# A quantised layer inside a six-layer decoder kernel: rounding on turned rows, the weights' part on ScalarE, the scales through memory, and every large step in two halves

## The chip, the cores and the metric

The kernel runs as one program on one core of a Trainium2 chip. The metric is device microseconds for one execution of the whole program, the median of a few runs; each profile is of one execution, with a time of its own. TensorE is called PE, VectorE DVE, ScalarE ACT, GpSimd POOL and SyncE SP, as in the profile.

## The reference, cut to what matters

The program is a decoder of two blocks (six layers, each followed by a layer norm) over `x` of 4 x 256 x 256. Only the second layer is touched. It treats each of the 4 batches as an expert, with `fside` (256 x 256 per batch) as the first weight and `ctx` (256 x 128 per batch) as the second:

```
def _smooth_quant_linear(x, w):
    amax_x = jnp.max(jnp.abs(x), axis=0)
    amax_w = jnp.max(jnp.abs(w), axis=0)
    s = jnp.sqrt(jnp.maximum(amax_x, EPS) / jnp.maximum(amax_w, EPS))
    s = jnp.maximum(s, EPS)
    xs = x / s
    ws = w * s
    x_scale = jnp.maximum(jnp.max(jnp.abs(xs), axis=-1, keepdims=True), EPS) / QMAX
    w_scale = jnp.maximum(jnp.max(jnp.abs(ws), axis=-1, keepdims=True), EPS) / QMAX
    x_q = jnp.clip(jnp.round(xs / x_scale), -QMAX, QMAX)
    w_q = jnp.clip(jnp.round(ws / w_scale), -QMAX, QMAX)
    return x_q @ w_q.T * x_scale * w_scale.T

def _expert_forward(xe, guw, dw):
    h = _smooth_quant_linear(xe, guw)
    gate, up = jnp.split(h, 2, axis=-1)
    a = jax.nn.silu(gate) * up
    return _smooth_quant_linear(a, dw)

x = _layernorm(x + _L0_xattn_ref(x, fside, ctx), axis=-1)
```

So there are two quantised products in a row. Each needs two kinds of maxima: over the tokens, one per feature, for `s`; then over the features, one per token (or per weight row), for the scales.

## The kernel before

The six layers run one after the other. Each is a program block of its own: the engines run their own lists of instructions, wait for each other by semaphores, and meet at a barrier at the block's end. Ahead of each layer stands a block of `layer_norm`, in which DVE normalises `x_res` by tiles, PE turns the tiles and ACT copies them into `xT`, features on the partitions. SP loads the layer's weights during that block (here `wT`, the first weight, and `ctxT`, the second, both with features on the partitions).

`quant_layer` runs the loop `lin` twice, once for each quantised product. `V` is the activation and `W` the weight, both with the contracted features on the 128 partitions and 1024 tokens or weight rows along the partition; the first product has two such chunks of features (`KT` = 2, 2048 numbers per partition), the second has one (1024 numbers). In each pass:

- DVE takes the maxima over the tokens (line 1194), ACT the root (1288), and DVE scales `V` into `vs` and `W` into `ws` (1201, 1202).
- PE turns `vs` and `ws` into PSUM by 128 x 128 tiles (1259), so that tokens and weight rows stand on the partitions, and DVE takes their maxima over the features there (1207). From them come the scales `sc` (1209) and their reciprocals `rsc` (1210), one number per partition and tile.
- The rounding is done on the unturned `vs` and `ws`, where the scale of a token runs along the partition. So the scales are spread: DVE writes them onto diagonals (1212, 1214), and PE multiplies a matrix of ones by these (1266), which puts each scale in every partition. DVE multiplies by them (1221), adds and caps a number that makes float32 round to integers (1222), and caps and subtracts it again into bf16 (1223).
- PE multiplies the bf16 integers (1273 in the first pass, 1278 in the second), all batches ahead of one signal `product`. DVE multiplies the products by both scales (1231, 1239), one of which is the spread one that ACT has copied into `row` (1290). In the first pass ACT's Silu (1293) and DVE's product (1236) give `a`, the activation of the second pass. In the second pass DVE writes `mix`, and POOL adds its eight tiles to `x_res` (1246).

The order on each engine is the order of the code. A wait stands in front of an instruction and holds all that is behind it on its engine.

Elsewhere in the program, two pieces of code do things like those that the change brings. The next layer stores routing weights in DRAM and loads rows of them into many partitions at once (lines 1358 and 1365), and the first layer multiplies with an operand read in steps of 16 numbers (line 985, by the `over` of line 975):

```
975	over = lambda ap: ap.rearrange("p c d -> p d c").unsqueeze(1).to_broadcast([P, s, s, s])
985	ins = dve.tensor_tensor(m(n), rows(x(n)), over(blk_u[:, second(n), second(n)]), ALU.mult)
1358	sp.dma_start(weight[n % 2][rows, :], comb_rows[expert].rearrange("t a n -> (t a n)")
1359	             .partition_broadcast(rows.stop - rows.start)).then_inc(weight_loaded[n % 2], 16)
1365	sp.dma_start(comb_rows[:, :, a, :], comb_t[a * 32:a * 32 + E, :, :]).then_inc(comb_stored, 16)
733	done = act.activation(v[q][:, tile, :, :].rearrange("p h n -> p (h n)"),
734	                      ps[:, j, (tile % 2) * D:(tile % 2 + 1) * D], ACT.Copy,
735	                      scale=rk_inv[:, tile:tile + 1])
```

## Time and profile before

| what | value |
|---|---|
| median of 3 runs | 1970.52 us (1970.38, 1970.52, 1976.68) |
| the profiled execution's own time | 1975.4 us |
| its span, from the first to the last instruction | 1973.6 us |
| PE busy | 1834.4 us (93%) |
| DVE busy | 1281.2 us (65%) |
| ACT busy | 1002.5 us (51%) |
| POOL busy | 147.6 us (7%) |
| first instruction of the layer's own block, to the end of its last | 1180.71 to 1247.30 us |

The shares are means over six layers. The layer in question is 3.4% of the span, and what a change in it is worth is read from that stretch.

### The profile page before, as it was taken

The numbers are of one execution on the slowest core, as the hardware profiler recorded it, in microseconds if no ns is written. First come the engines' busy times: TensorE is split into PE (matmuls) and PEld (weight loads), VectorE is DVE, ScalarE is ACT, GpSimd is POOL, SyncE is SP. The second block draws the span as 40 slices with busy tenths as digits, with TensorE's granted clock in tenths as the row PEclk, the third lists the DMA queues.
The fourth block names the chain that finished last, engine by engine and source line by source line (L and its number), as shares of the span: only waits on it lengthen the run. The fifth ranks groups of instructions, "written<-read, shape, count | busy, mean of one in ns | idle before, by whom it ended". The sixth has DMA issues, their size and how long they took to land. (4 is left out here: it accounts for less than half of the span.)

```text
span 1973.6 us, 29532 instructions
## 1 busy us (share of the span) xinstructions
PE 1834.4 (93%) x9972; PEld 1329.4 (67%) x9972; DVE 1281.2 (65%) x3325; ACT 1002.5 (51%) x2341; POOL 147.6 (7%) x125
## 2 busy tenths in 40 slices
PE   6899999999999999999999874899999999999897
PEld 3678768777776876877787662455555566776654
DVE  5788888788877878888888758422223544454535
ACT  5667776676666767667767441211111344444411
POOL 1011011101101101110110100100000000000000
PEclk8899999999999999999999886899999999999999
DMA  2101110110111011011011100032232000000010
GB/s 88 33 12 28 40 28 16 35 38 14 27 39 29 15 36 40 7 33 40 15 27 26 22 33 0 26 92 80 89 93 78 27 27 27 13 14 12 20 40 29
DMA packets 134867, 68.45 MB, mean 35 GB/s; under 512 B 108720, under 2 KB 117424, under 8 KB 134448
## 3 DMA queue, kind: packets, MB, share of 16 engines
q1 hardware_dynamic: 134704, 66.45, 13.2%
q8 instruction: 81, 1.33, 0.3%
q14 instruction: 82, 0.67, 0.1%
HBM read 59.01 MB, written 7.41 MB: 34 GB/s over the span
## 5 line engine op out<-in xcount | busy, mean ns | idle before, releaser
L440 PE MATMUL ps<-xT,w_in 128*128 128x512 f32 x512 | 227.3, 602 | 15.1 <-DMA w_in<-in_w_in 7.1
L440 PEld LDWEIGHTS ps<-xT,w_in 128*128 128x128 f32 x512 | 97.7, 193 | 135.1 <-issue 126.9
L1383 PE MATMUL ps<-xT,m_w 128*128 128x512 f32 x400 | 181.4, 596 | 1.1 <-PEq L108 1.1
L922 DVE SCALAR_TENSOR_TENSOR conv<-raw,conv_cur,conv 128x1020 f32<-128x1020 f32 (+2 forms) x96 | 121.8, 1283 | 46.4 <-ACT conv L699 44.1
L1420 ACT ACTIVATE m_sg<-ps 128x512 f32<-128x512 f32 x50 | 29.9, 597 | 220.7 <-PE ps L1383 220.7
L1463 DVE TENSOR_TENSOR m_mid<-ps,m_weight 128x512 f32<-128x512 f32 x44 | 30.4, 692 | 165.4 <-PE ps L1383 165.4
L922 DVE SCALAR_TENSOR_TENSOR vT<-raw,conv_cur,vT 128x1020 f32<-128x1020 f32 (+2 forms) x96 | 135.2, 1409 | 2.3
L1383 PEld LDWEIGHTS ps<-xT,m_w 128*128 128x128 f32 x400 | 76.5, 192 | 76.4 <-issue 73.9
L466 PE MATMUL ps<-w_z,xT 128*128 128x256 f32 x512 | 126.5, 380 | 0.0
L594 PE MATMUL ps<-w_out,E 128*128 128x256 f32 x512 | 115.9, 380 | 0.0
L466 PEld LDWEIGHTS ps<-w_z,xT 128*128 128x128 f32 x512 | 96.4, 191 | 19.6 <-issue 7.7
L1834 ACT ACTIVATE x_pT<-ps 128x512 f32<-128x512 f32 x64 | 38.2, 597 | 134.0 <-PE ps L1747 134.0
L594 PEld LDWEIGHTS ps<-w_out,E 128*128 128x128 f32 x512 | 95.2, 191 | 11.7
L696 ACT ACTIVATE raw<-ps 128x1024 f32<-128x1024 f32 x64 | 65.0, 1016 | 70.7 <-PE ps L440 36.9
L1391 PEld LDWEIGHTS ps<-m_w,m_hid 128*128 128x128 f32 x400 | 75.9, 190 | 31.4 <-issue 23.4
L1391 PE MATMUL ps<-m_w,m_hid 128*128 128x256 f32 x400 | 94.4, 379 | 0.0
L1046 DVE STREAM_TRANSPOSE UT<-U 32x128 f32<-32x128 f32 x256 | 76.7, 300 | 21.2 <-ACT U L763 18.6
L956 DVE SCALAR_TENSOR_TENSOR Bm<-ps,c_neg,E 128x128 f32<-128x128 f32 x256 | 77.4, 344 | 16.1 <-PE ps L507 11.7
L1869 DVE COPY x_oT<-ps 128x512 f32<-128x512 f32 x32 | 22.1, 692 | 97.0 <-PE ps L1757 97.0
L662 POOL TENSOR_TENSOR conv<-out_x,z_silu 128x256 f32<-128x256 f32 x64 | 59.1, 955 | 327.8 <-DVE out_x L1071 327.8
L1862 DVE CUSTOM_DVE_ANT_0 x_hidden<-ps,x_hide 128x256 f32<-128x256 f32 x128 | 48.9, 420 | 47.8 <-PE ps L1739 47.8
L1757 PE MATMUL ps<-x_pT,x_ctxN 128*128 128x256 f32 x256 | 71.3, 401 | 4.5 <-DVE x_res L1874 2.7
(291 smaller groups left out, 4007.6 us busy)
## 6 DMA issues: line engine op xcount, KB each, us to landing
m_w<-in_m_w SPq DMA_DIRECT2D x25, 384.0 KB, 3.3
w_in<-in_w_in SPq DMA_DIRECT2D x16, 512.0 KB, 4.6
m_weight<-m_comb_rows SPq DMA_DIRECT2D x20, 256.0 KB, 4.2
x_w<-in_x_w SPq DMA_DIRECT2D x8, 640.0 KB, 3.8
w_z<-in_w_in SPq DMA_DIRECT2D x16, 256.0 KB, 3.2
w_out<-in_w_out SPq DMA_DIRECT2D x16, 256.0 KB, 2.9
d_blocks_out<-blk_uu SPq DMA_DIRECT2D x16, 256.0 KB, 2.9
f_raw<-in_f_w SPq DMA_DIRECT2D x8, 384.0 KB, 3.0
```

Of the source, the lines that this page charges most:

```text
L440: done = pe.matmul(ps[:, 2 * (ct % 2) + h, :], w_in[:, c, ct * P:(ct + 1) * P], k.xT[:, c, h * 512:(h + 1) * 512], start=c == 0, stop=c == ...
L466: done = pe.matmul(ps[:, tile // 2, (tile % 2) * D:(tile % 2 + 1) * D], k.xT[:, c, tile * P:(tile + 1) * P], w_z[:, c, :], start=c == 0, s ...
L594: done = pe.matmul(ps[:, 4 + b, c * D:(c + 1) * D], osT[:, h, tile * P:(tile + 1) * P], w_out[:, h, :], start=h == 0, stop=h == GQA - 1)
L662: pool.tensor_tensor(os[:, 2 * b + 1, :, :], out_x[:, b, :, :], zs[q][:, 2 * b + 1, :, :], ALU.mult)\
L696: act.activation(raw[:, ct, :], region(ct % 2), ACT.Copy).then_inc(raw_done, 1)
L922: ins = dve.scalar_tensor_tensor(to, src, conv_cur[:, w:w + 1], to, ALU.mult, ALU.add)
L956: dve.scalar_tensor_tensor(Bm[:, unit(b, h, c), :], part(b, 0), c_neg[q][:, 2 * b + c, h:h + 1], E[:, b, h, c, :], ALU.mult, ALU.mult)
L1046: done = dve.transpose(UTs[n + 1][col:col + w, own_u, to:to + w], U[row:row + w, own_u, col:col + w])
L1383: done = pe.matmul(ps[:, 4 + 2 * half + m, :], w_gu[q][:, m, c, :], k.xT[:, c, half * HALF:(half + 1) * HALF], start=c == 0, stop=c == KT - 1)
L1391: done = pe.matmul(ps[:, tile // 2, (tile % 2) * D:(tile % 2 + 1) * D], hid[:, half, j * P:(j + 1) * P], w_down[q], start=isinstance(n, in ...
L1757: done = pe.matmul(ps[:, 4 + b % 2, h * S:(h + 1) * S], ctxN[:, 2 * b + j, :], pT[:, n % 2, j, :], start=j == 0, stop=j == 1)
L1862: done = dve.tensor_tensor_reduce(out=hidden[:, n % 2, c, :], in0=ps[:, n % 2, c * S:(c + 1) * S], in1=hide[:, n // GQA, :], scale=1.0, sc ...
```

## The change

The rounding moves to the turned rows. There the scale of a token is one number per partition, so nothing has to be spread for it: DVE multiplies the turned `V` in PSUM by `rsc` into `vr`, adds and caps; PE turns `vr` back (`turn_back`); DVE caps and subtracts into `vq` (`quantise_v`). The weights go the same way in `wr`, with ACT's multiply-and-add into `wr`, DVE's two caps (`limit_w`), PE's turn and ACT's subtraction into `wq`. ACT also scales `W` into `ws`, by eight (four) instructions, in place of DVE.

The one scale that has still to be spread goes through memory: SP stores `sc[:, lin, :]` (8 numbers per partition) in DRAM and loads the 1024 numbers back into all 128 partitions. They arrive in the order partition, tile; ACT copies them into the order tile, partition (`copy_row`), reading in steps of 8 numbers. The diagonals and the matmuls with ones are gone.

All large steps are in two halves of four tiles (two batches), each with its own signal: scaling, turning, maxima, rounding, products, gating, Silu. The maxima of the first weight move into the layer norm's block ahead, behind the last normalising instruction of DVE. In the second pass, DVE adds the last four tiles of `mix` to `x_res` in one instruction, and POOL the first four.

```diff
+        def weight_maxima(dve):
+            dve.wait_ge(w_loaded, 16)
+            dve.tensor_reduce(amax[:, 1, 0:KT * B], wT[:].rearrange("p c b s -> p (c b) s"), AX.X, ALU.max, apply_absolute_value=True)
+            dve.memset(shift[:, 0:1], ROUND)
+            dve.memset(shift[:, 1:2], -ROUND)
-        layer_norm(k, load_first, clear=k.delta_sems)
+        layer_norm(k, load_first, clear=k.delta_sems, then=weight_maxima)
+        @block.sync
+        def _(sp):
+            for lin in range(2):
+                sp.wait_ge(sc_ready, lin + 1)
+                sp.dma_start(scales_dram[lin], sc[:, lin, :]).then_inc(row_stored, 16)
+                sp.wait_ge(row_stored, 16 * lin + 16)
+                sp.dma_start(rows[lin][:], scales_dram[lin].rearrange("p t -> (p t)").partition_broadcast(P)).then_inc(row_loaded, 16)
         @block.vector
-                dve.tensor_tensor(slabs(ws[:])[:, 0:n, :], W[lin], col(s, 0), ALU.mult).then_inc(scaled, 1)
-                for q in range(2):
-                    dve.tensor_tensor(diag[:, q, :, :], ...).then_inc(diag_ready, 1)
-                dve.tensor_tensor(diag_sc[:], ...).then_inc(diag_ready, 1)
-                for q, (src, dst) in enumerate(((vs, vq), (ws, wq))):
-                    dve.wait_ge(rows_ready, 3 * lin + q + 1)
-                    steps.done(dve, dve.tensor_tensor(flat(src), flat(src), r.unsqueeze(1).to_broadcast([P, kt, B * S]), ALU.mult))
-                    steps.done(dve, dve.tensor_scalar(flat(src), flat(src), ROUND, ROUND + QMAX, ALU.add, ALU.min))
-                    dve.tensor_scalar(flat(dst), flat(src), ROUND - QMAX, ROUND, ALU.max, ALU.subtract).then_inc(quantised, 1)
+                def limit_w(h):
+                    dve.wait_ge(w_shifted, 2 * lin + h + 1)
+                    dve.tensor_scalar(own_half(wr, h, kt), own_half(wr, h, kt), ROUND + QMAX, ROUND - QMAX, ALU.min, ALU.max)\
+                        .then_inc(w_limited, 1)
+                def quantise_v(h):
+                    dve.wait_ge(v_back, 2 * lin + h + 1)
+                    dve.tensor_scalar(vq[:, 0:kt, h * HB:(h + 1) * HB, :].rearrange("p c b s -> p c (b s)"),
+                                      by_chunk(half_of(0, h, kt), kt), ROUND - QMAX, ROUND, ALU.max, ALU.subtract)\
+                        .then_inc(v_quantised, 1)
+                for h in range(2):
+                    steps.done(dve, dve.tensor_tensor(by_row(own_half(vr, h, kt), kt), by_row(half_of(0, h, kt), kt),
+                                                      rsc[:, 0, h * HT:(h + 1) * HT].unsqueeze(2).to_broadcast([P, HT, kt * P]),
+                                                      ALU.mult))
+                    dve.tensor_scalar(own_half(vr, h, kt), own_half(vr, h, kt), ROUND, ROUND + QMAX, ALU.add, ALU.min)\
+                        .then_inc(v_limited, 1)
+                limit_w(0)
+                quantise_v(0)
+                limit_w(1)
+                quantise_v(1)
...
+                    dve.wait_ge(mixed, NT)
+                    own_t = slice(NT - TAIL, NT)
+                    dve.tensor_tensor(k.x_res[:, own_t, :], k.x_res[:, own_t, :], mix[:, own_t, :], ALU.add)
         @block.gpsimd
-            for t in range(NT):
+            for t in range(NT - TAIL):
         @block.tensor
-                    for h in range(2):
-                        done = pe.matmul(ps[:, bank + h, :], k.c(C_ONE), d[:, 4 * h:4 * h + 4, :], start=True, stop=True)
+                for q, src, limited, sem in ((0, vr, v_limited, v_back), (1, wr, w_limited, w_back)):
+                    for h in range(2):
+                        pe.wait_ge(limited, 2 * lin + h + 1)
+                        turn_back(q, src, kt, h, sem)
+                for h in range(2):
+                    pe.wait_ge(v_quantised, 2 * lin + h + 1)
+                    pe.wait_ge(w_quantised, 2 * lin + h + 1)
...
         @block.scalar
+            def copy_row(lin):
+                act.wait_ge(row_loaded, 16 * lin + 16)
+                act.activation(row[lin][:], rows[lin][:].rearrange("q (p t) -> q t p", t=NT), ACT.Copy).then_inc(row_copied, 1)
+                            done = act.activation(ws[:, c, b, :], W[lin][:, c, b, :], ACT.Copy, scale=s[:, 0, c * B + b:c * B + b + 1])
+                        done = act.activation(own_half(wr, h, kt)[:, at], half_of(1, h, kt)[:, at], ACT.Identity,
+                                              bias=shift[:, 0:1], scale=rsc[:, 1, h * HT + t:h * HT + t + 1])
+                if lin == 0:
+                    copy_row(0)
+                for h in range(2):
+                    act.wait_ge(w_back, 2 * lin + h + 1)
+                    act.activation(wq[:, 0:kt, h * HB:(h + 1) * HB, :].rearrange("p c b s -> p c (b s)"),
+                                   by_chunk(half_of(1, h, kt), kt), ACT.Identity, bias=shift[:, 1:2]).then_inc(w_quantised, 1)
+                if lin == 1:
+                    copy_row(1)
```

On DVE, in the first pass, this stands from the scales to the maxima of the second weight before (a row is line, operation, what it writes and reads, and the sizes per partition):

```order
L1209 TENSOR_SCALAR q_sc<-q_top 128x16 [waits vector_step]
L1210 RECIPROCAL q_rsc<-q_sc 128x16 [waits vector_step]
L1212 TENSOR_TENSOR q_diag<-const,q_rsc 128x1024 [waits vector_step]
L1212 TENSOR_TENSOR q_diag<-const,q_rsc 128x1024
L1214 TENSOR_TENSOR q_diag_sc<-const,q_sc 128x1024
L1221 TENSOR_TENSOR q_vs<-q_vs,ps 128x2048 [waits q_rows_ready]
L1222 TENSOR_SCALAR q_vs<-q_vs 128x2048 [waits vector_step]
L1223 TENSOR_SCALAR q_vq<-q_vs 128x2048 [waits vector_step]
L1221 TENSOR_TENSOR q_ws<-q_ws,ps 128x2048 [waits q_rows_ready]
L1222 TENSOR_SCALAR q_ws<-q_ws 128x2048 [waits vector_step]
L1223 TENSOR_SCALAR q_wq<-q_ws 128x2048 [waits vector_step]
L1225 TENSOR_REDUCE q_amax<-ctxT 128x4
```

And at the same place now, with the changed kernel's own line numbers:

```order
L1257 TENSOR_SCALAR q_sc<-q_top 128x16 [waits vector_step]
L1259 RECIPROCAL q_rsc<-q_sc 128x16 [waits q_sc_ready]
L1274 TENSOR_TENSOR q_vr<-ps,q_rsc 128x1024 [waits q_rsc_ready]
L1277 TENSOR_SCALAR q_vr<-q_vr 128x1024 [waits vector_step]
L1274 TENSOR_TENSOR q_vr<-ps,q_rsc 128x1024
L1277 TENSOR_SCALAR q_vr<-q_vr 128x1024 [waits vector_step]
L1264 TENSOR_SCALAR q_wr<-q_wr 128x1024 [waits q_w_shifted]
L1269 TENSOR_SCALAR q_vq<-ps 128x2x512 [waits q_v_back]
L1264 TENSOR_SCALAR q_wr<-q_wr 128x1024 [waits q_w_shifted]
L1269 TENSOR_SCALAR q_vq<-ps 128x2x512 [waits q_v_back]
L1284 TENSOR_REDUCE q_amax<-ctxT 128x4
```

The diagonals and the weights' multiplication are gone from DVE, all steps have half their size, and the last one of each half reads PSUM.

On ACT, from the root of the first pass to that of the second, there stood:

```order
L1288 ACTIVATE q_root<-q_ratio 128x8 [waits q_ratio_ready]
L1290 ACTIVATE q_row<-ps 128x1024 [waits q_rows_ready]
L1293 ACT_TABLE_LOAD
L1293 ACTIVATE q_sg<-q_gate 128x1024 [waits q_gated]
L1288 ACT_TABLE_LOAD
```

And now:

```order
L1371 ACTIVATE q_root<-q_ratio 128x8 [waits q_ratio_ready]
L1376 ACTIVATE q_ws<-q_wT,q_s 128x256 [waits q_s_ready]
L1376 ACTIVATE q_ws<-q_wT,q_s 128x256 x7
L1382 ACTIVATE q_wr<-ps,q_shift,q_rsc 128x256 [waits q_rsc_ready]
L1382 ACTIVATE q_wr<-ps,q_shift,q_rsc 128x256 x7
L1365 ACTIVATE q_row_by_tile<-q_row 128x1024 [waits q_row_loaded]
L1389 ACTIVATE q_wq<-ps,q_shift 128x2x512 [waits q_w_back] x2
L1396 ACT_TABLE_LOAD
L1396 ACTIVATE q_sg<-q_gate 128x512 [waits q_gated] x2
L1371 ACT_TABLE_LOAD
```

The copy of the loaded scales stands ahead of the two instructions that make `wq`, and so its wait for the DMA holds them. In the second pass it stands behind them.

## Rows read from the trace of the kernel before

**Rows 1.** The page, its first line.

```profile
span 1973.6 us, 29532 instructions
```

**Rows 2.** DVE in order of time: start, us, line, operation, count, [idle before <- releaser].

```profile
1176.74 2.68 DVE L129 TENSOR_SCALAR x_res<-x_res,ln_mv,ln_rstd 128x256 f32<-128x256 f32 x8
...
1180.71 2.29 DVE L1188 TENSOR_REDUCE q_amax<-q_wT 128x8 f32<-128x2048 f32 x1 [1.29 <-PEq L108]
1182.92 2.28 DVE L1194 TENSOR_REDUCE q_amax<-xT 128x8 f32<-128x2048 f32 x1
...
1186.56 2.29 DVE L1201 TENSOR_TENSOR q_vs<-xT,q_rs 128x2048 f32<-128x2048 f32 x1
...
1192.48 4.49 DVE L1207 TENSOR_REDUCE q_top<-ps 128x8 f32<-128x2048 f32 x2 [1.43 <-PE ps L1259]
1197.01 0.17 DVE L1209 TENSOR_SCALAR q_sc<-q_top 128x16 f32<-128x16 f32 x1
...
1202.43 2.29 DVE L1221 TENSOR_TENSOR q_vs<-q_vs,ps 128x2048 f32<-128x2048 f32 x1 [1.43 <-PE ps L1266]
...
1215.71 1.66 DVE L1231 SCALAR_TENSOR_TENSOR q_gate<-ps,q_sc,q_row 128x256 f32<-128x256 f32 x4 [2.63 <-PE ps L1273]
...
1220.23 1.22 DVE L1194 TENSOR_REDUCE q_amax<-q_a 128x4 f32<-128x1024 f32 x1
...
1229.00 0.17 DVE L1209 TENSOR_SCALAR q_sc<-q_top 128x16 f32<-128x16 f32 x1
...
1241.25 3.23 DVE L1239 SCALAR_TENSOR_TENSOR q_mix<-ps,q_sc,q_row 128x256 f32<-128x256 f32 x8 [1.21 <-PE ps L1278]
```

**Rows 3.** PE in order of time, the first pass.

```profile
1188.91 3.54 PE L1259 MATMUL ps<-const,q_vs 128*128 128x128 f32 x16 [9.00 <-DVE q_vs L1201]
1192.28 1.91 PE L1259 MATMUL ps<-const,q_ws 128*128 128x128 f32 x16
...
1212.01 3.59 PE L1273 MATMUL ps<-q_vq,q_wq 128*128 128x256 bf16 x16 [6.12 <-DVE q_wq L1223]
```

**Rows 4.** Three stretches: busy time of PE, PEld, DVE, ACT, POOL; granted clock; DMA.

```profile
1188.90:1192.00 3.10, 3.09 (x15) 3.09 (x16) 2.16 (x1) 0.00 (x0) 0.00 (x0) 0.50 0.00 0
1192.00:1198.70 6.70, 2.19 (x19) 1.95 (x17) 6.11 (x6) 0.00 (x0) 0.00 (x0) 0.99 0.00 0
1224.00:1230.70 6.70, 3.67 (x16) 3.27 (x16) 5.19 (x7) 0.00 (x0) 0.00 (x0) 0.50 0.01 2
```

**Rows 5.** ACT in order of time: the first layer, then this one.

```profile
67.39 3.22 ACT L733 ACTIVATE v<-ps,rk_inv 128x256 f32<-128x256 f32 x8 [1.33 <-PE ps L479]
...
1177.69 2.65 ACT L159 ACTIVATE xT<-ps 128x256 f32<-128x256 f32 x8 [1.22 <-PE ps L147]
...
1206.97 1.28 ACT L1293 ACT_TABLE_LOAD   x1
```

**Rows 6.** POOL in order of time, the second pass.

```profile
1241.81 5.49 POOL L1246 TENSOR_TENSOR x_res<-x_res,q_mix 128x256 f32<-128x256 f32 x8 [85.18 <-DVE q_mix L1239]
```

**Rows 7.** Groups by shape: busy us, mean ns of one.

```profile
L1222 DVE TENSOR_SCALAR q_vs<-q_vs 128x1024 f32<-128x1024 f32 x1 | 0.7, 693 | 0.0
L1290 ACT ACTIVATE q_row<-ps 128x1024 f32<-128x1024 f32 x2 | 2.0, 1024 | 36.6 <-PE ps L1266 36.6
L1869 DVE COPY x_oT<-ps 128x512 f32<-128x512 f32 x32 | 22.1, 692 | 97.0 <-PE ps L1757 97.0
L985 DVE TENSOR_TENSOR blk_m<-blk_t,blk_uu 128x512 f32<-128x512 f32 x16 | 16.6, 1038 | 0.6
```

**Rows 8.** The store of line 1365: issue ns, first and last start; landing.

```profile
L1365 SPq DMA_DIRECT2D m_comb_rows<-m_comb_t x4: 599/601/680, 1277.6 to 1279.6; - x4
...
DMA to landing us min/median/max: 2.0/2.0/2.3
```

**Rows 9.** SP in order of time: the loads of line 1358 behind that store.

```profile
1281.56 2.23 SPq L1358 DMA_DIRECT2D m_weight<-m_comb_rows  x4
```

**Rows 10.** All 44 loads of line 1358: time to landing.

```profile
DMA to landing us min/median/max: 3.2/4.3/4.9
```

More of the change, by code:

```diff
@@ L99, in c, with layer_norm @@
         return self.const[:, at:at + n]
-def layer_norm(k, load=None, clear=()):
+def layer_norm(k, load=None, clear=(), then=None):
     nc, ln, n = k.nc, k.ln, k.norms
@@ L130, in _ @@
                                   ALU.subtract, ALU.mult).then_inc(ln["normed"], 1)
+            if then is not None:
+                then(dve)
         @block.gpsimd
@@ L1228, in _ @@
+                pair = lambda ap: ap.rearrange("p (t n) -> p t n", t=2)
                 if lin == 0:
[L1229 to L1233 removed]
@@ L1234, in _ @@
-                    dve.wait_ge(gated, 2)
-                    dve.wait_ge(silud, 1)
-                    steps.done(dve, dve.tensor_tensor(a[:], sg[:], up[:], ALU.mult))
+                    for h in range(2):
+                        dve.wait_ge(product, h + 1)
+                        for q, dst in enumerate((gate, up)):
+                            for b in range(h * HB, (h + 1) * HB):
+                                ins = dve.scalar_tensor_tensor(pair(dst[:, b, :]), pair(product_at(0, b, q)),
+                                                               sc[:, 1, 2 * b + q:2 * b + q + 1], row[0][:, 2 * b:2 * b + 2, :],
+                                                               ALU.mult, ALU.mult)
+                            ins.then_inc(gated, 1)
@@ L1237, in _ @@
+                    dve.wait_ge(gated, 4)
+                    for h in range(2):
+                        own_b = slice(h * HB, (h + 1) * HB)
+                        dve.wait_ge(silud, h + 1)
+                        ins = dve.tensor_tensor(a[:, own_b, :], sg[:, own_b, :], up[:, own_b, :], ALU.mult)
+                    steps.done(dve, ins)
                 else:
                     for t in range(NT):
-                        dve.scalar_tensor_tensor(mix[:, t, :], ps[:, t // 2, (t % 2) * D:(t % 2 + 1) * D],
-                                                 sc[:, 0, t:t + 1], row[:, t // 2, :], ALU.mult, ALU.mult).then_inc(mixed, 1)
+                        b = t // 2
+                        if t % HT == 0:
+                            dve.wait_ge(product, 2 + t // HT + 1)
+                        dve.scalar_tensor_tensor(pair(mix[:, t, :]), pair(product_at(1, b, t % 2)),
+                                                 sc[:, 0, t:t + 1], row[1][:, 2 * b:2 * b + 2, :], ALU.mult, ALU.mult).then_inc(mixed, 1)
@@ L1272, in _ @@
                             for c in range(kt):
[L1273 to L1274 removed]
+                                done = pe.matmul(product_at(0, b, q), wq[:, c, b, q * P:(q + 1) * P], vq[:, c, b, :],
                                                  start=c == 0, stop=c == kt - 1)
[L1276 to L1280 removed]
@@ L1288, in _ @@
                 act.activation(root[:, 0, 0:n], ratio[:, 0, 0:n], ACT.Sqrt).then_inc(root_ready, 1)
-                act.wait_ge(rows_ready, 3 * lin + 3)
-                act.activation(row[:], ps[:, 6:8, :].rearrange("p a (b s) -> p (a b) s", s=S), ACT.Copy).then_inc(row_sb, 1)
-                if lin == 0:
-                    act.wait_ge(gated, 1)
-                    act.activation(sg[:], gate[:], ACT.Silu).then_inc(silud, 1)
+                act.wait_ge(s_ready, lin + 1)
+                for h in range(2):
+                    for c in range(kt):
+                        for b in range(h * HB, (h + 1) * HB):
+                            done = act.activation(ws[:, c, b, :], W[lin][:, c, b, :], ACT.Copy, scale=s[:, 0, c * B + b:c * B + b + 1])
+                    done.then_inc(w_scaled, 1)
```

143 lines of the change are left out of this document (83 added, 60 removed).

## The prediction

> **What bounds the kernel now.** I first read the layer's stretch of DVE in order of time [rows 2]; the span has 1973.6 us [rows 1], and only the 66.6 us from 1180.71 to POOL's end at 1241.81 + 5.49 = 1247.30 [rows 2, 6] are touched, with the barrier ahead. The reader is to see that this layer runs as one chain, and that DVE is nearly all of it. From the scales at 1197.01 DVE stops twice: 1.43 us ahead of line 1221, for the matmuls with ones, and 2.63 us ahead of line 1231, for the products. PE [rows 3] works in short bursts and then waits. ACT [rows 5] and POOL [rows 6] have almost nothing to do. So work taken off DVE counts in full, unless what takes its place is late.
>
> Then I read PE's clock [rows 4]. At 1188.9 PE had been idle 9 us; it ran at a granted 0.50, that is 1.2 GHz, and 16 turns took 3.54 us, some 0.205 apart. Behind them it was granted 0.99 (2.4 GHz), and 16 turns took 1.91, some 0.113 apart. In the second pass it stayed at 0.50 through all 16 turns. More turning is therefore dear or cheap by what stands ahead of it, and I work with both.
>
> I cut the layer at four instructions of DVE that both kernels have, and work out each stretch anew.
>
> **Ahead of the layer.** DVE ends normalising at 1176.74 + 2.68 = 1179.42, then waits for ACT's last copy (1177.69 + 2.65 = 1180.34) and 0.37 of barrier [rows 2, 5]. The moved maxima take 2.29 in that gap and beyond it, two tiny memsets about 0.1: DVE is done at 1181.8, the barrier brings 1182.2, and the next maxima, now at 1182.92, start there. **Gain 0.7.** The weight has to be in by 1179.4 instead of 1180.7.
>
> **Maxima to scales, first pass** (1182.92 to 1197.01, 14.1 us). The scaling of V starts 3.64 in, as now. A half has 1024 numbers per partition, 1.22 us as in the maxima at 1220.23; the first is ready at 4.86, and PE starts at 4.92 instead of 1188.91 - 1182.92 = 5.99. ACT scales W in eight instructions like line 733, whose eight take 3.22 [rows 5]: from 3.4 to 6.6, beside it (PE wants the first half at 8.2, the second at 9.1, so it has 1.6 us of cover). PE's four halves follow without a gap: V done at 4.92 + 3.54 = 8.5, W at 4.92 + 5.28 = 10.2 (1.91 behind 1192.28). DVE's maxima, 1.13 apart in a stream, begin at 6.8; the second V half ends at 9.7, the W halves at 10.9 and 12.0. Scales at 12.1. **Gain 2.0**; 1.0 if PE stays at 0.50 for W (16 x 0.205 in place of 1.91, less DVE's queue).
>
> **Scales to the next maxima, first pass** (1197.01 to 1220.23, 23.2 us). Time runs from the start of the scales. Reciprocals stand at 0.46. DVE, by halves: multiply 1.22, add and cap 0.69 [rows 7], again both, so to 4.3; `limit_w(0)` 0.69 to 5.0; `quantise_v(0)` reads PSUM, where 512 numbers take 0.692 [rows 7], so 1024 take 1.22, to 6.1; `limit_w(1)` to 6.8, `quantise_v(1)` to 7.9, the maxima of `ctxT` to 9.1. ACT's eight multiply-and-adds take some 3.2 and are ahead of both caps. PE turns back V from 2.5 to 6.0 at 0.50, then W: the first half by 7.1 to 8.0, the second by 8.1 to 9.6.
>
> Now the scales' way, which DVE does not see. SP's store goes out at 0.2. The nearest rows are the next layer's: four stores in a row, the last issued at 1279.6 and landed 2.0 later, and the first dependent load at 1281.56 [rows 8, 9]. So my load goes out at 2.2. That layer's loads bring one row of 1024 numbers into 48 to 80 partitions each, two to a row, and land in 3.2 to 4.9, median 4.3 [rows 10]; mine does 128 partitions at once, twice the bytes, but has the queue to itself. I take 4.3: loaded at 6.5 (5.4 to 7.4). The copy into tile order has 1024 numbers, 1.02 if read in a row [rows 7]; line 985 reads one operand in steps and takes 1.038 for 512 numbers, where 0.692 is usual [rows 7], 1.5 times. I take 1.55: it is read in steps too. Copied at 8.05 (6.4 to 8.95). Only then may ACT make `wq`, for which PE's products wait, and behind them DVE's gating: 1.02 and 0.1 for its bias, to 9.15 and 10.2.
>
> The products, 3.59 in all for the first pass [rows 3], are two halves of 1.8 at the slow clock: 9.2 to 11.0 and to 12.8. Gating takes 1.66 per four [rows 2]: 11.05 to 12.7, 12.85 to 14.5. Silu's halves run beside it, and its table load, 1.28 [rows 5], in the wait ahead (it ends at 11.5, Silu is first wanted at 11.9; without that cover up to 1.3 more). The two halves of `a` end at 15.85. **Gain 7.3.**
>
> **Maxima to scales, second pass** (1220.23 to 1229.00, 8.8 us). As in the first, with halves of 512: V's first half is ready 0.5 earlier (512 numbers at 0.69 in place of 1024 at 1.22), W on ACT no longer stands behind V, the last two maxima follow PE by 0.7. At PE's 0.50, V is turned by 5.2 and W by 6.8; scales at 7.6. **Gain 1.2.**
>
> **Scales to the end, second pass** (1229.00 to 1247.30, 18.3 us). DVE's rounding ends at 4.9, `wq` at 6.3, the products at 7.5 with PE slow. The scales' way is as long as before: loaded 6.5, copied 8.05. So DVE waits 3 us for it, and it sets the end: eight multiplications 3.23 to 11.3, then DVE's own addition of 1024 numbers, 1.22, to 12.65. POOL's four tiles, at 5.49/8 each, end at 11.5, beside it. **Gain 5.6**, of which some 1.5 are POOL's tail (now 1247.30 against DVE's end at 1244.48, 2.8, and then 1.3).
>
> **Sum:** 0.7 + 2.0 + 7.3 + 1.2 + 5.6 = 16.8 us. The profiled execution took 1975.4, its span and 1.8 around it; so 1958.6 for that one. It lies 4.9 above the median of the runs shown, 1970.5. Against the median: **1953.7 us**. A measurement of this kernel can tell some 0.3%, 5.9 us, from no change.
>
> **Bounds.** With the load at 3.2, the copy at 1.02 and PE at 2.4 GHz in the products, the third stretch gains 2.1 more (then PE's turning back of W sets it) and the last 1.55 (then the products do): 20.4, 1950.1. With the load at 4.9 and its issue behind the store late, 0.9 is lost twice, and 1.0 to PE's clock in the first turning: 14.0, 1956.5.
>
> A page bears on the copy. The Trainium skill, "Advanced Engine Details and Errata", section SBUF Cachelines, says that a read gets full speed only while accesses stay on a 16-byte line, and that at least two are needed on each. Steps of 8 numbers, 32 bytes, meet a new line with every read. Line 985's 1.5 times agrees that steps cost; no ACT row here shows one. By it my estimate is half speed, at most 2.05 for the copy, and 0.5 lost twice.
>
> **The rivals.**
> - *The scales are in before PE is done* (0.10): the case of the lower bound, 1950. For it: a lone load, behind which no other stands.
> - *Every step of the copy costs a read of its own* (0.10): half speed, at most twice line 1290's 1.02, 2.05. Line 985 speaks for a price of steps, and at 1.5 times against the whole of it. Both stretches that hold a copy lose 0.5: 15.8, 1954.7. It is the rule of the Trainium skill cited above.
> - *The load is well over its rows* (0.05): all 128 partitions fetch the same 4 KB. Each microsecond of lateness counts twice, since ACT's queue in the first pass and DVE in the second both stand behind it; 2.5 more give 1958.7. Up to 5.4 more the gain still shows.
> - *The change does not do what it says* (0.06): the way through memory takes back what DVE saves. That needs 5.5 to 11 us of extra lateness, and gives 1965 to 1976.
> - *Slower* (0.04): the same wait, beyond the point where it eats all of 16.8/2 = 8.4 and 3 more: a load landing after 16 us rather than 4.3, for 1977 and over. For it speaks only that pieces of 32 bytes are written and reread; against it, the 44 loads with a worst of 4.9.
>
> **How the numbers follow.** The forecast has 0.65. Faster by over 0.3% holds it and the first three rivals, 0.90; within 0.3% the fourth, 0.06; slower 0.04. The range runs from under the lower bound, 1948, to 1962: above the upper bound by the 6.3 us over which the runs shown spread, since a median may fall on their upper side. It leaves out the last two rivals and a little.
>
> **What would show it.** Right: the maxima of line 1188 end ahead of the barrier; from the scales to the next maxima 16 us instead of 23.2; in the second pass a DVE wait of about 3 us ahead of `mix`, put down to ACT's copy, whose own releaser is the DMA; the copy over 1.3 us; DVE's `x_res` addition last. Wrong: the copy not waiting for the DMA; PE's turning back of W as the releaser of `wq`; a DVE wait ahead of `limit_w`; a gain outside of this layer.

## The result, and the profile after

The changed kernel took 1948.72 us, the median of four runs, against 1971.95 of the kernel before: a ratio of 0.9878, 95% interval 0.983 to 0.9927. A second measurement (experiment 1) gave 0.9884, 0.9862 to 0.9907. It is faster by about 23 us, or 1.2%; 16.8 were predicted, to 1953.7 us. The sign was right, and the layer's own gain lies within 0.6 us of the sum, though it came in part by other ways than forecast. The step that failed is the one that said that only the 66.6 us of the layer, with the barrier ahead, are touched: 5.6 us were won behind it, in code that the change does not edit.

The changed kernel's profiled execution has a span of 1939.1 us. Here is its layer in order of time (start, duration, engine, line, operation, count, idle time before it and what ended that), cut to the four instructions at which the prediction cut it and to the way of the scales. Line 1257 answers to line 1209 in [rows 2], line 1237 to line 1194, line 1307 to line 1239.

```profile
1161.81 0.06 DVE L119 MEMSET ln_eps<- 128x1 f32 x1 [0.36 <-PEq L205]
1168.39 2.28 DVE L1192 TENSOR_REDUCE q_amax<-q_wT 128x8 f32<-128x2048 f32 x1
1171.00 2.29 DVE L1237 TENSOR_REDUCE q_amax<-xT 128x8 f32<-128x2048 f32 x1 [0.31 <-PEq L108]
...
1183.48 0.17 DVE L1257 TENSOR_SCALAR q_sc<-q_top 128x16 f32<-128x16 f32 x1
1183.68 0.33 SPq L1225 DMA_DIRECT2D q_scales<-q_sc  x1
1185.09 0.33 SPq L1227 DMA_DIRECT2D q_row<-q_scales  x1
1189.02 2.10 ACT L1365 ACTIVATE q_row_by_tile<-q_row 128x1024 f32<-128x1024 f32 x1 [1.29 <-DMA q_row<-q_scales]
1189.61 2.54 PE L1333 MATMUL ps<-const,q_wr 128*128 128x128 f32 x16
1191.32 2.12 ACT L1389 ACTIVATE q_wq<-ps,q_shift 128x1024 bf16<-128x1024 f32 x2 [0.20 <-PE ps L1333]
1192.58 2.04 PE L1357 MATMUL ps<-q_vq,q_wq 128*128 128x256 bf16 x16 [0.42 <-ACT q_wq L1389]
1193.72 0.88 DVE L1292 SCALAR_TENSOR_TENSOR q_gate<-ps,q_sc,q_row_by_tile 128x256 f32<-128x256 f32 x2 [1.34 <-PE ps L1357]
...
1198.31 1.22 DVE L1237 TENSOR_REDUCE q_amax<-q_a 128x4 f32<-128x1024 f32 x1
...
1205.76 0.17 DVE L1257 TENSOR_SCALAR q_sc<-q_top 128x16 f32<-128x16 f32 x1
...
1211.38 0.69 ACT L1389 ACTIVATE q_wq<-ps,q_shift 128x512 bf16<-128x512 f32 x1 [0.17 <-PE ps L1333]
1211.97 2.03 ACT L1365 ACTIVATE q_row_by_tile<-q_row 128x1024 f32<-128x1024 f32 x1
1214.04 3.23 DVE L1307 SCALAR_TENSOR_TENSOR q_mix<-ps,q_sc,q_row_by_tile 128x256 f32<-128x256 f32 x8 [3.67 <-ACT q_row_by_tile L1365]
1217.30 1.23 DVE L1311 TENSOR_TENSOR x_res<-x_res,q_mix 128x1024 f32<-128x1024 f32 x1
1218.85 0.06 DVE L119 MEMSET ln_eps<- 128x1 f32 x1 [0.33 <-PEq L1160]
```

The reader is to see three things. The store is followed by the load 1.41 us later, and the copy starts 3.93 behind the load's issue (3.32 in the second profile of this kernel). In the first pass the copy (2.10) ends 0.2 ahead of `wq`, which waits for TensorE. In the second pass the copy has no DMA ahead of it: the load was issued at 1207.36 and landed 3.7 later, and the copy stands behind `wq` in ScalarE's queue; VectorE then waits 3.67 for it.

Experiment 1 gave each kernel a second profile. The table puts all four beside the prediction; each stretch runs between starts of the named instructions (us).

| stretch | before, two profiles | changed, two profiles | gain of the means | predicted |
|---|---|---|---|---|
| start of the norm to the first maxima of V | 10.17, 10.17 | 9.19, 9.20 | 0.98 | 0.7 |
| maxima to scales, first pass | 14.09, 13.82 | 12.48, 12.74 | 1.35 | 2.0 |
| scales to the next maxima | 23.22, 23.25 | 14.83, 15.07 | 8.29 | 7.3 |
| maxima to scales, second pass | 8.77, 8.77 | 7.45, 7.61 | 1.24 | 1.2 |
| scales to the start of the next norm | 18.67, 18.52 | 13.09, 13.09 | 5.51 | 5.6 |
| the layer | 74.92, 74.54 | 57.05, 57.71 | 17.35 | 16.8 |
| from there to the end of the span | 725.93, 725.86 | 720.25, 720.33 | 5.6 | 0 |

The two gains make some 22.9 us, and the medians differ by 23.2 and, in the second measurement, 22.7. The profile of the changed kernel that stands above is shorter than that of before by 34.5: 17.9 in the layer, 5.7 behind it, and 10.9 ahead of it, where the norm starts at 1161.81 instead of 1172.75. The last is no part of the effect: in 14 profiles of the study this start lies anywhere from 1161.8 to 1175.6, for both families of kernels, with the same code ahead.

### The profile page after: what moved, and what is told of

It is laid out like the page before. It is cut to its first block and busy times, and to the rows that moved or that the text cites. A ratio compares the mean times of both kernels' runs of the same rounds, so it can differ in the third digit from the quotient of the medians.

```text
span 1939.1 us, 29621 instructions
## 1 busy us (share of the span) xinstructions
PE 1817.1 (94%) x9996; PEld 1322.4 (68%) x9996; DVE 1269.0 (65%) x3331; ACT 1019.4 (53%) x2374; POOL 144.5 (7%) x121
```

## The experiments

**1. Both kernels again, unchanged.** Is the time outside of the layer won for good?

Changed kernel:

> The changed kernel itself, unchanged. Theory 1 (only the quantised layer and the norm behind it gained; the 10.9 us that the changed kernel's profile gained ahead of the layer come from the granted clock of TensorE, which differs between executions): in this profile the layer's norm starts again at another time than 1161.8 us of the span, anywhere from 1160 to 1180, the layer from its norm's first DVE row to that of the next norm takes 57.0 within 1 us, and the median of more runs is 17 to 20 us below the kernel before. Rival (the change also moves unchanged layers for good): the norm starts at 1161.8 within 2 us again, and the median is 22 us or more below.

Kernel before:

> The kernel before, unchanged, for a second profile of it and for what a measurement tells from no change. Theory 1: ratio 1 within 0.3%; the layer's norm starts away from 1172.75 us by several us in this profile, the layer takes 74.9 within 1 us. Rival: the norm starts at 1172.75 within 2 us.

Measured: the changed kernel 1947.93 us (six runs), ratio 0.9884 (0.9862 to 0.9907); the kernel before 1970.17 against its own 1970.63, ratio 0.9991 (0.9975 to 1.0007). The first rows of the two norms, VectorE in order of time, first of the changed kernel's second profile, then of before's:

```profile
1170.16 0.06 DVE L119 MEMSET ln_eps<- 128x1 f32 x1
...
1227.87 0.06 DVE L119 MEMSET ln_eps<- 128x1 f32 x1 [0.33 <-PEq L1160]
```

```profile
1175.60 0.06 DVE L119 MEMSET ln_eps<- 128x1 f32 x1 [0.36 <-PEq L203]
...
1250.14 0.06 DVE L119 MEMSET ln_eps<- 128x1 f32 x1 [3.20 <-PEq L1157]
```

Each theory was right in one half. The start at 1170.16 instead of 1161.81 shows that the 10.9 us ahead of the layer were chance. But the spans, 1948.2 and 1976.0, leave 720.3 and 725.9 behind the layer, within 0.1 of the first profiles: what is won there comes again.

**2. The end of the layer put off.** Four kernels in which nothing but a few useless additions stands behind the layer's last one: two or four of GpSimd in the kernel before, one or two of VectorE in the changed one. They leave nothing out.

```diff
                 pool.tensor_tensor(k.x_res[:, t, :], k.x_res[:, t, :], mix[:, t, :], ALU.add)
+            for t in range(2):
+                pool.tensor_tensor(mix[:, t, :], mix[:, t, :], mix[:, t, :], ALU.add)
```

```diff
                     dve.tensor_tensor(k.x_res[:, own_t, :], k.x_res[:, own_t, :], mix[:, own_t, :], ALU.add)
+                    dve.tensor_tensor(gate[:], up[:], up[:], ALU.add)
```

Before, two and four additions:

> The kernel before, with two idle additions of GpSimd on the tile that nobody reads any more, behind its last addition: everything behind the layer comes 1.4 us later, and no instruction there changes. From the next norm to the end the kernel before took 725.9 us in two profiles and the changed one 720.3 in two. Theory (the changed kernel wins its 5.5 us behind the layer because the same work meets other stretches of TensorE's low clock): the stretches of 0.50 at 12.8, 272 and 627 us behind the norm's variance move or vanish, and the 725.9 changes by 0.5 us or more, in either direction. Rival (the gain behind the layer does not depend on when it ends, but on what the changed kernel leaves behind, its code or its memory): 725.9 within 0.3 us, with the same three stretches.

> The same with four such additions, 2.8 us later. Theory: again another time than 725.9 us from the next norm to the end, by 0.5 us or more, and another one than with two additions. Rival: 725.9 within 0.3 us.

Changed, one and two additions:

> The changed kernel with one more addition of 1024 numbers by VectorE behind its last one, into a tile that nobody reads any more: everything behind the layer 1.2 us later. Theory (what the work behind the layer takes depends on when it meets the low clock): from the next norm's variance to the end it takes another time than the 716.8 and 716.9 us of the changed kernel by 0.4 us or more. Rival (the changed kernel itself keeps the work behind it free of the low clock): 716.9 within 0.2 us, and no stretch of 0.50 before the last norm.

> The same with two such additions, 2.5 us later. Theory: again another time, and with one of the two a stretch of 0.50 comes back in the layer of experts, at its end or 627 us behind the norm. Rival: 716.9 within 0.2 us in both.

Each of the four ran once, with one profile: 1967.36, 1968.73, 1958.40 and 1945.89 us, times that say little alone. Measured, from the profiles (us; the layer of experts, and the last layer ahead of the final norm, each run from the variance row of the norm ahead to that of the norm behind):

| kernel | layer | behind it, to the end | layer of experts | last layer |
|---|---|---|---|---|
| before, two profiles | 74.92, 74.54 | 725.93, 725.86 | 275.37, 275.29 | 94.11, 94.11 |
| before, two additions more | 75.78 | 725.3 | 276.40 | 92.42 |
| before, four additions more | 77.21 | 721.5 | 272.55 | 92.41 |
| changed, two profiles | 57.05, 57.71 | 720.25, 720.33 | 271.70, 271.81 | 92.41, 92.42 |
| changed, one addition more | 58.67 | 724.8 | 276.24 | 92.41 |
| changed, two additions more | 58.17 | 720.5 | 271.91 | 92.41 |

Four useless additions (the next norm starts 2.3 us later behind the scales) make the rest of the kernel before 4.4 us shorter, and one (1.2 us later) makes the rest of the changed kernel 4.5 longer. That answers for the theory, by one profile each: a delay at the layer's end alone changes what the untouched layers take, and either kernel can have the long or the short version. Two additions in the kernel before moved the sum by 0.6 only, because the layer of experts became 1.1 longer and the last one 1.7 shorter; two in the changed kernel left it where it was, against what was expected of them, so not every delay tells. The granted clock goes with it. The windows are four stretches behind the next norm's start (0 to 10, 10 to 30, 260 to 290 and 620 to 650 us); columns are busy time of PE, PEld, DVE, ACT and POOL, PE's granted clock, DMA share and GB/s. First before:

```profile
1247.67:1257.67 10.00, 8.88 (x26) 4.59 (x27) 6.53 (x28) 3.33 (x11) 0.00 (x0) 0.70 0.25 80
1257.67:1277.67 20.00, 20.00 (x76) 12.54 (x75) 5.87 (x35) 5.38 (x7) 0.00 (x0) 0.91 0.01 2
1507.67:1537.67 30.00, 26.70 (x84) 14.76 (x83) 13.49 (x36) 7.64 (x15) 0.20 (x1) 0.94 0.11 36
1867.67:1897.67 30.00, 26.57 (x77) 13.39 (x76) 13.84 (x41) 7.95 (x14) 0.00 (x0) 0.94 0.20 57
```

The changed kernel:

```profile
1218.86:1228.86 10.00, 9.27 (x29) 4.71 (x30) 6.52 (x28) 4.17 (x12) 0.00 (x0) 0.86 0.24 81
1228.86:1248.86 20.00, 20.00 (x82) 12.88 (x81) 6.55 (x36) 5.14 (x7) 0.00 (x0) 1.00 0.08 23
1478.86:1508.86 30.00, 26.60 (x84) 13.95 (x83) 14.44 (x37) 9.00 (x18) 0.20 (x1) 1.00 0.10 36
1838.86:1868.86 30.00, 27.84 (x83) 14.07 (x82) 11.96 (x36) 7.57 (x13) 0.00 (x0) 1.00 0.21 60
```

Before with four additions more:

```profile
1255.51:1275.51 20.00, 20.00 (x81) 12.69 (x80) 6.44 (x36) 5.26 (x7) 0.00 (x0) 1.00 0.08 23
1505.51:1535.51 30.00, 26.69 (x82) 14.46 (x81) 14.40 (x37) 8.34 (x16) 0.20 (x1) 0.94 0.10 35
1865.51:1895.51 30.00, 27.84 (x84) 14.02 (x83) 13.15 (x40) 8.03 (x15) 0.00 (x0) 1.00 0.24 70
```

The changed kernel with one addition more:

```profile
1231.81:1241.81 10.00, 8.88 (x26) 4.61 (x27) 6.52 (x28) 3.74 (x11) 0.00 (x0) 0.74 0.24 81
1241.81:1261.81 20.00, 20.00 (x72) 12.66 (x71) 4.80 (x30) 4.98 (x7) 0.00 (x0) 0.83 0.00 1
1851.81:1881.81 30.00, 26.57 (x83) 13.74 (x82) 14.81 (x44) 7.95 (x14) 0.00 (x0) 1.00 0.18 58
```

In the second stretch PE is busy all 20 us in all four, so it is not idle time that differs: the matmuls got 0.91 or 0.83 of the clock in the kernels with the long layer of experts, and 1.00 in those with the short one. In the last stretch 0.94 goes with 94.11 us, 1.00 with 92.41. One thing goes with the long layer of experts in all 14 profiles. Over the first 10 us behind the norm's start the granted clock is 0.70 to 0.77 in the five with a layer of experts of 275.3 to 276.4 us, and 0.80 to 0.86 in the nine with 271.7 to 272.6. How long TensorE idled ahead of the norm does not tell them apart: 4.89 us both in experiment 3, with 276.18, and in experiment 6, with 272.30. So what decides whether a low stretch comes there is not shown; that a delay of the layer's end can bring it or take it away, with no code of the change, is. The Trainium skill, "TensorE: Matmul & The Clock Gate", section What's actually happening, says that the look at TensorE's activity by which the clock is granted runs on by itself, whatever the kernel does, so that the place at which the clock changes varies; that the same work meets a low stretch or none when it begins 1.2 or 2.3 us later agrees with that. It also has the low clock follow upon idle time; the 0.83 and 0.91 here stand over 20 us in which the profile, whose ends of matmuls are modelled, shows no idle time of PE, and there the measurement decides.

**3. The halves undone.** Every wait for a half waits for both; instructions and order stay.

```diff
-                        dve.wait_ge(sem, 2 * lin + h + 1)
+                        dve.wait_ge(sem, 2 * lin + 2)
...
-                        pe.wait_ge(limited, 2 * lin + h + 1)
+                        pe.wait_ge(limited, 2 * lin + 2)
...
-                    act.wait_ge(w_back, 2 * lin + h + 1)
+                    act.wait_ge(w_back, 2 * lin + 2)
```

> The changed kernel with every wait for a half turned into a wait for both halves; the instructions and their order stay. If the halves are what lets TensorE and ScalarE work beside DVE, the sum of the steps in the trace gives: first scaling 1.2 later, first quantising of V and W about 1 to 2 later, products 1 and gating 1.7 behind each other instead of beside, second pass about half of each: 6 to 9 us slower than the changed kernel, 10 to 14 faster than before. Rival (the halves buy little, the gain is the work taken off DVE): 0 to 3 us slower than the changed kernel.

Measured: 1963.8 us (nine runs), ratio 0.9961 (0.9943 to 0.9978), some 16 us slower than the changed kernel. The layer takes 72.37 us, 15.0 more than the changed kernel's mean, and only 2.4 less than before. Both expectations were too low. The profile is of the slowest of the nine runs, and behind the layer it has the long version, 724.7 us. That and the layer make 3.6 us less than before, under the 4.3 to 11.2 of the interval, so other runs most likely had the short one. The first pass from its scales on, in order of time:

```profile
1204.03 1.22 DVE L1269 TENSOR_SCALAR q_vq<-ps 128x1024 bf16<-128x1024 f32 x1 [3.10 <-PE ps L1333]
1205.18 0.68 DVE L1264 TENSOR_SCALAR q_wr<-q_wr 128x1024 f32<-128x1024 f32 x1
1205.91 3.33 PE L1333 MATMUL ps<-const,q_wr 128*128 128x128 f32 x16 [1.92 <-DVE q_wr L1264]
1209.28 2.12 ACT L1389 ACTIVATE q_wq<-ps,q_shift 128x1024 bf16<-128x1024 f32 x2 [6.30 <-PE ps L1333]
1211.54 3.02 PE L1357 MATMUL ps<-q_vq,q_wq 128*128 128x256 bf16 x16 [2.30 <-ACT q_wq L1389]
1214.67 0.88 DVE L1292 SCALAR_TENSOR_TENSOR q_gate<-ps,q_sc,q_row_by_tile 128x256 f32<-128x256 f32 x2 [6.55 <-PE ps L1357]
```

Five steps that overlapped now stand in a row, and each hands its wait on: VectorE waits 3.10 for V's turning, TensorE 1.92 for the cap of W that stands behind it in VectorE's queue, ScalarE 6.30, TensorE 2.30, VectorE 6.55. In the changed kernel the first two waits are gone and the others are 0.20, 0.42 and 1.34. This stretch took 23.77 us, no less than before. TensorE's clock is part of it: from 1212.16 to 1244.70, from the first pass's products to the layer's end, it was granted 0.50, while the changed kernel's products of the first pass had 1.00. The layer's 2.4 us without the halves are no more than two small parts bring alone (experiment 6: 1.0 and 1.6). So in this profile rounding on the turned rows and the way through memory give nothing by themselves: the new chain crosses between the engines more often than the old one, and it is the halves that hide the crossings.

**4. The copy read in a row.** ScalarE's copy reads its 1024 scales one behind the other.

```diff
-                act.activation(row[lin][:], rows[lin][:].rearrange("q (p t) -> q t p", t=NT), ACT.Copy)
+                act.activation(row[lin][:], rows[lin][:].rearrange("q (t p) -> q t p", t=NT), ACT.Copy)
```

> The changed kernel with ScalarE's copy of the scales reading its 1024 numbers one behind the other, so that the scales come out in the wrong order (the reordering is left out). If the 2.0 to 2.1 us of the copy are the price of steps of 32 bytes, it takes 1.02 to 1.1 us, the second pass ends 1.0 earlier, the first hardly moves since W's second turning stands beside the copy: 1.0 to 1.3 us faster than the changed kernel by the trace of the layer. Rival (the copy is slow for its size or for two writers of the same memory): it stays at 2.0 us.

Measured: 1947.63 us (six runs), ratio 0.9879 (0.9857 to 0.99), which cannot be told from the changed kernel by time. By the trace, in order of time:

```profile
1194.44 1.06 ACT L1365 ACTIVATE q_row_by_tile<-q_row 128x1024 f32<-128x1024 f32 x1 [0.71 <-DMA q_row<-q_scales]
...
1218.38 1.05 ACT L1365 ACTIVATE q_row_by_tile<-q_row 128x1024 f32<-128x1024 f32 x1
1219.46 3.23 DVE L1307 SCALAR_TENSOR_TENSOR q_mix<-ps,q_sc,q_row_by_tile 128x256 f32<-128x256 f32 x8 [2.68 <-ACT q_row_by_tile L1365]
```

The copy takes 1.05 instead of 2.03 to 2.10, VectorE's wait falls from 3.67 to 2.68, and the last stretch from 13.09 to 12.11. The first pass does not move (15.08 against 14.83 and 15.07). Steps of 32 bytes cost ScalarE twice the time, and 0.98 us on the path, once and not twice.

**5. VectorE reads the steps itself.** In the second pass the first four tiles' scales are read from the loaded row; ScalarE turns only the other four round.

```diff
+                        if t == 0:
+                            dve.wait_ge(row_loaded, 32)
+                        if t == HT:
+                            dve.wait_ge(row_copied, 2)
+                        by_tile = rows[1][:].rearrange("q (p t) -> q t p", t=NT) if t < HT else row[1][:]
```

> The changed kernel with the second pass's scales of the first four tiles read by VectorE itself from the loaded row, in steps of 32 bytes, while ScalarE turns only the other four round. If the 2.0 us of the copy are what VectorE waits for: its first multiplication starts as soon as the products are there, 2 us earlier; four of the eight cost 0.53 us rather than 0.40 if steps cost VectorE half as much again, as line 985 does: the layer is 1.5 us shorter than the changed kernel's 57.0 to 57.7. Rival (steps cost VectorE as much as ScalarE, twice): 0.8 us each, and the layer is 0.4 us shorter or less.

Measured: 1951.74 us (four runs), ratio 0.991 (0.9881 to 0.9938). The layer takes 55.86 us, 1.5 under the changed kernel's mean, as expected, but only 1.18 of it lies in the last stretch (13.09 to 11.91), where the edit stands; the rest is the spread of the stretches ahead. Order of time:

```profile
1217.83 1.12 ACT L1371 ACTIVATE q_row_by_tile<-q_row 128x512 f32<-128x512 f32 x1
1217.96 2.42 DVE L1312 SCALAR_TENSOR_TENSOR q_mix<-ps,q_sc,q_row 128x256 f32<-128x256 f32 x4 [1.73 <-PE ps L1358]
...
1220.29 1.65 DVE L1312 SCALAR_TENSOR_TENSOR q_mix<-ps,q_sc,q_row_by_tile 128x256 f32<-128x256 f32 x4
```

VectorE now waits for the products. Four multiplications with steps take 2.42, four without 1.65: 0.61 against 0.41 each, half as much again. The gain does not show in the runs, whose intervals are wider than that.

**6. Two parts of the change alone**, in the kernel before: the maxima of W moved into the norm, and four tiles of the last addition on VectorE.

```diff
+        layer_norm(k, load_first, clear=k.delta_sems, then=weight_maxima)
...
+                    dve.tensor_tensor(k.x_res[:, own_t, :], k.x_res[:, own_t, :], mix[:, own_t, :], ALU.add)
...
-            for t in range(NT):
+            for t in range(NT - TAIL):
```

> The kernel before with two parts of the change alone: the maxima of W moved into the norm, and the last four tiles added by VectorE instead of GpSimd. By the prediction's steps the first gives 0.7 us (1.0 by the trace of the changed kernel) and the second 1.5: the layer takes 72.2 to 72.8 us instead of 74.7. Rival (GpSimd's tail was not on the path, since the norm's own start waits for TensorE): the layer takes 73.7 to 74.0 us.

Measured: 1967.65 us (ten runs), ratio 0.9987 (0.9966 to 1.0009), which does not tell it from no change. Its one profile has a layer of 70.88 us, 3.9 less than before, more than either theory said. VectorE in order of time:

```profile
1171.84 2.28 DVE L1185 TENSOR_REDUCE q_amax<-q_wT 128x8 f32<-128x2048 f32 x1
...
1193.24 2.29 DVE L1226 TENSOR_TENSOR q_vs<-q_vs,ps 128x2048 f32<-128x2048 f32 x1 [0.58 <-PE ps L1274]
...
1231.32 3.23 DVE L1244 SCALAR_TENSOR_TENSOR q_mix<-ps,q_sc,q_row 128x256 f32<-128x256 f32 x8 [1.21 <-PE ps L1286]
1234.58 1.22 DVE L1248 TENSOR_TENSOR x_res<-x_res,q_mix 128x1024 f32<-128x1024 f32 x1
1236.14 0.06 DVE L119 MEMSET ln_eps<- 128x1 f32 x1 [0.33 <-PEq L1160]
```

The norm to the maxima gives 1.0 (10.17 to 9.18), the last stretch 2.3 (18.6, the mean of two, to 16.30). Of these only 1.6 stand where the edit is: from the start of `mix` to the next norm 4.82 us instead of 6.42 in both profiles of the kernel before. So GpSimd's tail was worth 1.6, close to the 1.5 forecast. The other 0.7 come ahead of `mix`, and 0.85 in the first pass, from shorter waits for the matmuls with ones, 1.02 instead of 1.60 and 0.58 instead of 1.43 [rows 2], in code that is the same. The interval reaches 6.7 us below the kernel before: it holds the layer's 3.9, but not 3.9 and the 4.7 by which the 721.2 us behind the layer are shorter. One profile is not the mean of ten runs, and not all ten can have had the short version.

**7. W's part back on VectorE**, in the same halves.

```diff
+                for h in range(2):
+                    own_b = slice(h * HB, (h + 1) * HB)
+                    dve.tensor_tensor(ws[:, 0:kt, own_b, :], W[lin][:, :, own_b, :],
+                                      factor_w[:, :, own_b].unsqueeze(3).to_broadcast([P, kt, HB, S]), ALU.mult).then_inc(w_scaled, 1)
...
+                    dve.tensor_tensor(by_row(own_half(wr, h, kt), kt), by_row(half_of(1, h, kt), kt),
+                                      rsc[:, 1, h * HT:(h + 1) * HT].unsqueeze(2).to_broadcast([P, HT, kt * P]),
+                                      ALU.mult).then_inc(w_shifted, 1)
```

> The changed kernel with W's scaling and W's multiplication by the inverse scales back on VectorE, in the same halves; ScalarE keeps the conversion to bf16, the copy of the scales and Silu. If work taken off VectorE counts in full: in the first pass W's scaling delays the maxima of V's first half from 1.38 to 2.9 us behind the start of the first half's turning, worth 0.6 at the scales, and two multiplications of 1.22 lie on the chain; in the second pass some 0.5 and two of 0.69: the layer is 5 us longer than the changed kernel's 57.0 to 57.7. Rival (VectorE has waits in which this work fits, and ScalarE's share is cover only): 0 to 2 us longer.

Measured: 1952.26 us (five runs), ratio 0.9914 (0.9886 to 0.9942). The layer takes 59.78 us, 2.4 over the changed kernel's mean, for 7.4 us more work on VectorE (two scalings of 2.35 and 1.29, two multiplications of 1.22 and two of 0.68). Order of time:

```profile
1198.78 1.22 DVE L1268 TENSOR_TENSOR q_wr<-ps,q_rsc 128x1024 f32<-128x1024 f32 x1
...
1201.77 1.22 DVE L1268 TENSOR_TENSOR q_wr<-ps,q_rsc 128x1024 f32<-128x1024 f32 x1
...
1205.89 0.87 DVE L1300 SCALAR_TENSOR_TENSOR q_gate<-ps,q_sc,q_row_by_tile 128x256 f32<-128x256 f32 x2
...
1227.47 3.23 DVE L1315 SCALAR_TENSOR_TENSOR q_mix<-ps,q_sc,q_row_by_tile 128x256 f32<-128x256 f32 x8 [3.26 <-ACT q_row_by_tile L1373]
```

Neither theory: VectorE's wait ahead of the gating (1.34 in the changed kernel) is gone, and the one ahead of `mix` is 3.26 instead of 3.67. Two thirds of the extra work fits into waits, there and ahead of the maxima; 2.4 us is on the path.

**8. Experiment 5, with TensorE kept busier.** Two more idle matmuls behind the second pass's products.

```diff
+            for _ in range(2):
+                pe.matmul(ps[:, 4, :], k.c(C_ID), k.xT[:, 0, 0:4 * P], start=True, stop=True)
```

> The kernel in which VectorE reads the first four tiles' scales in steps itself, and two of the norm's idle matmuls more on TensorE behind the second pass's products, so that less of its wait of 4.8 us ahead of the next norm is idle. Theory (the low clock at the norm's start comes from that wait): the norm's own eight idle matmuls start at the high clock and take 3.7 us in place of 5.6, and the layer behind begins up to 1.4 us earlier. Rival (two are too few, or the norm's chain on VectorE sets its end): 5 us or more, and the layer behind begins no earlier. The time is 1.0 to 3 us below the changed kernel, which a measurement of this kernel hardly tells from none.

Measured: 1944.12 us (six runs), ratio 0.988 (0.9845 to 0.9915). TensorE in order of time:

```profile
1217.09 1.88 PE L1366 MATMUL ps<-xT,const 128*128 128x512 f32 x4
1222.12 5.37 PE L145 MATMUL ps<-xT,const 128*128 128x512 f32 x8 [3.15 <-PEq L1160]
```

The rival holds in the main: the norm's idle matmuls still take 5.37 us (5.64 in experiment 5), 3.15 us without work ahead of them remain, and from the norm's start to the layer behind it are 8.29 us instead of 8.56. It is the lowest median of the study, but its interval covers the changed kernel's; no version was shown to beat it.

## Why the prediction's sum held inside the layer, and its size was wrong

- **Only the layer is touched** (66.6 us of the span): this is what failed. The layer's own gain, 17.35 us, is 0.55 from the 16.8 of the sum; the other 5.6 lie behind it. They are: the norm behind the layer, 9.56 us to 7.98 in the first profiles, since its matmuls get 0.86 of the clock instead of 0.70; some 2.0 more in the layer of experts (275.33 to 271.75 in all); and 1.7 in the last layer, with 0.3 between. Experiment 2 shows that a delay of the layer's end alone can take all three of these away, and can bring the first two. The 0.3 is another thing: the layer between takes 48.4 us in all five profiles of the kernel before and its variants and 48.1 in all nine of the changed one's, whenever it begins; its cause is not shown. The prediction had named "a gain outside of this layer" as a sign that it was wrong, and it was. It read the clock [rows 4] only inside the layer.
- **Ahead of the layer**, 0.7: 0.98. The maxima of line 1192 run behind the last normalising and end ahead of the barrier, as said; the start of V's maxima no longer waits for them. Experiment 6 gives the same 1.0.
- **Maxima to scales, first pass**, 2.0: 1.35. The first turning ran at 1.2 GHz (granted 0.50), and W's 16 turns took 2.53 us rather than the 1.91 of [rows 3], between the two cases that the prediction named (2.0 and 1.0).
- **Scales to the next maxima**, 7.3: 8.29, for several reasons that partly cancel. The store was followed by the load after 1.41, not 2.0; the load landed in 3.3 to 3.9 over the two profiles, not 4.3; the copy took 2.10, not 1.55. In the first profile it was done 7.64 behind the scales, where 8.05 were said. `wq` came at 7.84, released by TensorE's turning of W, which the prediction listed as a sign against it. The main part is the products: their 16 instructions took 2.04 us, where 1.8 for each half was taken from [rows 3]; TensorE, which had turned W just ahead, was granted 1.00 for them (1192.5 to 1194.7), where the low clock had been taken.
- **Maxima to scales, second pass**, 1.2: 1.24.
- **Scales to the end**, 5.6: 5.51. The copied scales were there 8.24 us behind the scales, almost the 8.05 forecast, and VectorE's wait, 3.67 for 3, is put down to ScalarE's copy. Its cause is another one: the load had landed at 5.3, and the copy stood behind `wq` in ScalarE's queue until 6.2. That 8.24 came out so close to 8.05 is luck: a load 1.2 early, a queue that kept the copy waiting 0.9, and a copy 0.48 too long. VectorE's addition is last, as said, and GpSimd's tail is worth the 1.5 (1.6, experiment 6).
- **The rivals.** *Every step of the copy costs a read of its own* holds: 2.03 to 2.10 us, half the speed of a read in a row (1.05). The Trainium skill, "Advanced Engine Details and Errata", section SBUF Cachelines, says so much: a read that meets a new 16-byte line each time has a penalty. The trace agrees for ScalarE at a factor of two; VectorE pays half as much again (0.61 against 0.41 in experiment 5). The price was paid once and not twice, since in the first pass TensorE's turning covers it. *The scales are in before PE is done* came true in the first pass alone, by 0.2 us in the first profile and 1.0 in the second, and by another way than its own, with a copy at twice its price. *The load is well over its rows* did not happen, nor did the two rivals that lose the gain.
- **"Work taken off VectorE counts in full"** was the premise of the reading, and experiments 3 and 7 limit it. W's part is worth 2.4 us of 7.4 removed, and without the halves 15.0 of the 17.35 us are lost, since VectorE then waits for what it used to do itself, and TensorE has the low clock. The prediction worked out the halves inside each step, and so came out near the sum without naming which part of the change carried it.

## What to carry to other kernels

Handing a busy engine's steps to idle ones lengthened the chain here by a crossing each; price the crossings first, and take the overlap (halves here) as the part that earns the time. Where a layer ends can change the tensor engine's clock in all that follows, so a forecast of a few per mille needs a term for the unchanged work behind it, of either sign (here 4 to 5.6 us), and a change that saves one or two microseconds can be lost there or doubled. Compare stretches between named instructions over two profiles of each kernel before a difference is believed.

## What the runs showed of the hardware

- The same untouched instructions behind the layer took 720.25 to 725.93 us; a delay of about 1.2 us ahead of them cost 4.5 more, and one of about 2.3 us in the other kernel saved 4.4, by one profile each.
- A stretch of 20 us in which TensorE is busy throughout was granted 0.83 to 1.00 of its clock. Its work just ahead of it was the same in all of them: the norm's turns, eight matmuls of 512 columns, and the gate's matmuls of 16.
- The same code ahead of the layer took 1161.8 to 1175.6 us from one execution to the next. That is why single times tell little below some 10 us here.
- A store of 128 pieces of 32 bytes let a dependent load be issued 1.41 us behind the store's issue, and 512 KB, the same 4 KB to every partition, landed 3.3 to 3.9 us behind theirs, in the nine profiles that have them.
- Reading in steps of 32 bytes: ScalarE 2.0 times, VectorE, with one operand of two, 1.5 times.
